# Ternary weights made by ScalarE alone, diagonals one by one, down weight loads in front of the chunks' loads

**Profiler page.** One profiled execution on the slowest core, in us unless ns is written; L12 is line 12 of the kernel. 1 busy time (PEld: TensorE's weight loads), 2 busy tenths in 40 slices (PEclk: granted clock), 3 DMA queues, 4 the chain that ended last, 5 costly groups with the idle time before them and its releaser, 6 DMA issues.

```text
span 955.2 us, 19508 instructions
## 1 busy us (share of the span) xinstructions
PE 813.2 (85%) x7717; PEld 442.4 (46%) x7789; DVE 725.5 (76%) x1657; ACT 502.5 (53%) x1001; POOL 541.6 (57%) x535
## 2 busy tenths in 40 slices
PE   5203678999899989999899989998999999998995
PEld 2102335554455445544555455544554455445552
DVE  4963649876888678877887698868877788779774
ACT  3304435565456555654656555655555555555563
POOL 4396534477436753676437744575367535764375
PEclk9655779999999999999999999999999999999999
DMA  8206300002100220012001200012002200120001
GB/s 322 67 0 243 113 1 2 1 1 99 35 2 1 68 68 1 2 58 76 2 2 34 80 23 1 1 67 68 2 1 68 68 1 2 34 100 2 1 7 39
DMA packets 20539, 42.07 MB, mean 44 GB/s; under 512 B 2736, under 2 KB 3408, under 8 KB 20064
## 3 DMA queue, kind: packets, MB, share of 16 engines
q1 hardware_dynamic: 20112, 39.94, 12.1%
q0 software_dynamic: 336, 0.88, 0.4%
HBM read 32.42 MB, written 8.39 MB: 43 GB/s over the span
## 4 chain that ended last, share of the span: by engine, by line
PE 57%; DVE 17%; ACT 9%; POOL 9%; DMA 4%; issue 3%; SPq 0%; POOLq 0%; DVEq 0%
PE bank L972 10%; PE bank L904 10%; PE bank L989 9%; PE bank L892 5%; PE bank L949 4%; PE bank L1005 4%; PE bank L978 3%; PE bank L969 3%; PE bank L961 2%; ACT area L548 2%; PE bank L930 2%; DMA xT<-in_x_T 2%; POOL area L359 2%; DVE area L803 2%; DVE area L799 1%
## 5 line engine op out<-in xcount | busy, mean ns | idle before, releaser
L409 POOL TENSOR_TENSOR area<-area,up_s 128x512 f32<-128x512 f32 (+1 forms) x96 | 111.6, 1167 | 118.1 <-DVE area L799 117.8
L413 POOL TENSOR_TENSOR area<-area 128x512 f32<-128x512 f32 (+1 forms) x96 | 111.3, 1163 | 21.0 <-DVE area L803 17.5
L904 PE MATMUL bank<-w_eff,xT 128*128 128x512 f32 x256 | 115.8, 598 | 2.6 <-DMA xT<-in_x_T 1.4
L972 PE MATMUL bank<-w_c,area 128*128 128x512 f32 x256 | 115.1, 592 | 0.0
L548 ACT ACTIVATE area<-area,small 128x512 f32<-128x512 f32 (+1 forms) x96 | 65.1, 678 | 73.7 <-DVE area L799 73.7
L989 PE MATMUL bank<-w_up,work_bf 128*128 128x512 bf16 (+1 forms) x376 | 89.8, 357 | 4.3 <-DVE area L803 3.5
L989 PE MATMUL bank<-w_gate,work_bf 128*128 128x512 bf16 (+1 forms) x360 | 85.0, 356 | 6.4 <-ACT work_bf L544 5.5
L803 DVE SCALAR_TENSOR_TENSOR area<-area,bank 128x512 f32<-128x512 f32 (+1 forms) x96 | 60.5, 630 | 32.9 <-ACT area L548 32.9
L1005 PE MATMUL bank<-w_down,area 128*128 128x512 bf16 (+1 forms) x344 | 80.8, 383 | 5.2 <-ACT area L557 4.7
L799 DVE TENSOR_TENSOR area<-bank,gate_s 128x512 f32<-128x512 f32 (+1 forms) x96 | 60.2, 628 | 31.3 <-PE bank L989 31.2
L390 POOL TENSOR_TENSOR area<-area 128x640 f32<-128x640 f32 x32 | 49.3, 1542 | 54.6 <-DVE area L721 54.6
(11 more groups left out here) (187 smaller groups left out, 1894.3 us busy)
## 6 DMA issues: line engine op xcount, KB each, us to landing
xT<-in_x_T SPq DMA_DIRECT2D x32, 256.0 KB, 2.8
xw<-in_x_tok SPq DMA_DIRECT2D x32, 256.0 KB, 2.9
out<-xw SPq DMA_DIRECT2D x32, 256.0 KB, 2.0
area<-in_ffn_wd SPq DMA_DIRECT2D x4, 688.0 KB, 6.4
xw<-in_ffn_wg SPq DMA_DIRECT2D x10, 256.0 KB, 4.0
xw<-in_ffn_wu SPq DMA_DIRECT2D x10, 256.0 KB, 4.9
area<-in_w_qkv SPq DMA_DIRECT2D x1, 1536.0 KB, 14.2
area<-in_w_cond SPq DMA_DIRECT2D x1, 1024.0 KB, 10.7
```

Of the source, the lines that this page charges most:

```text
L409: nc.gpsimd.tensor_tensor(hid_u[s][:, lo:hi], hid_g[s][:, lo:hi], up_s[:, lo:hi], ALU.mult).then_inc(hid_ok.sem[s], 1)
L413: nc.gpsimd.tensor_tensor(hid_u[s][:, lo:hi], hid_u[s][:, lo:hi], hid_t[s][:, lo:hi], ALU.mult).then_inc(hid_ok.sem[s], 1)
L904: last = MM(B[1][:, :], xT[s][:, c, :], w_eff[:, c, :], start=c == 0, stop=c == KC - 1)
L972: MM(B[0][:, :], x1T[s][:, c, :], w_c2[:, c, 0:D], start=c == 0, stop=False)
```

**Starting point.**

| what | before |
|---|---|
| time, median of 3 | 957.46 us |
| the profiled execution: its time / its span | 957.01 us / 955.2 us |
| TensorE matmul busy | 813.2 us (85%) |
| VectorE busy | 725.5 us (76%) |
| ScalarE busy | 502.5 us (53%) |
| GpSimd busy | 541.6 us (57%) |
| start of the first w_eff matmul of the token loop (L904) | 116.58 us |
| mean granted clock of TensorE | 0.952 |

**Computes.**

```python
# conditioning weight: codebook quantisation with a low-rank term
wg = (weight + lora_delta).reshape(O, I // GROUP, GROUP)
normalized = wg / exp(scale_log)
quantized = cb[searchsorted(thresholds, normalized)]
w_eff = ((quantized - normalized) + normalized) * scale + lora_delta
# attention weights (Wq, Wk, Wv, Wo): ternary, one scale for each matrix
scale = 1.0 / clip(mean(abs(w)), 1e-5, None)
q = clip(round(w * scale), -1.0, 1.0) / scale
# feed-forward weights (Wg, Wu: 1376 x 512; Wd: 512 x 1376): int8 by row
ws = maximum(max(abs(W), axis=1) / 127, 1e-8)
Wq = clip(round(W / ws), -127, 127)
# then, with these weights
x = x + attn(x @ w_eff.T)
x = x + ffn(cond2(x))          # cond2: linear plus gated experts of rank 16
```

**Modification.** GpSimd's two passes over the ternary weights are gone. ScalarE does all three: it scales, rounds by adding a large constant, and takes the sign of what is left when the constant is subtracted. ScalarE's scaling of the rope tables moves behind the gate and up chunks, and its column means of w_eff move behind the eviction of chunk 5. GpSimd's diagonal waits for VectorE's. VectorE normalises the codebook behind the addition of the low-rank term. The down weights 0 and 1 are issued before chunk 4, down 2 and 3 before and behind chunk 6.

```diff
+        less_magic = sb("less_magic", [P, 1])
...
-            for c in range(BUFS, FC):
+
+            def load_down(q):
+                sp.dma_start(d_f[q], d["ffn_wd"][q]).then_inc(ld_d[q], 16)
+
+            sp.wait_ge(w_eff_mid, 1)
+            load_down(0)
+            load_down(1)
+            load_rows(BUFS)
+            load_rows(BUFS + 1)
+            sp.wait_ge(cast_ready, 4)
+            load_down(2)
+            load_rows(BUFS + 2)
+            load_down(3)
+            for c in range(BUFS + 3, FC):
                 load_rows(c)
-                q = c - (FC - KC)
-                if q >= 0:
-                    if q < 2:
-                        sp.wait_ge(w_eff_mid, 1)
-                    else:
-                        sp.wait_ge(cast_ready, 4)
-                    sp.dma_start(d_f[q], d["ffn_wd"][q]).then_inc(ld_d[q], 16)
...
+            nc.gpsimd.memset(less_magic[:, :], -MAGIC)
...
             pool.wait_ge(prep, 2)
+            pool.wait_ge(diag_ok, 1)
             nc.gpsimd.tensor_tensor(diag2.rearrange("p (j n) -> p j n", n=P), rows(ident, KC * KC),
...
-            pool.wait_ge(ste_ok, 1)
-            for j, (src, _) in enumerate(ternary):
-                pool.wait_ge(tern_scale, j + 1)
-                nc.gpsimd.tensor_scalar(src, src, 1.0, MAGIC, ALU.min, ALU.add).then_inc(tern_round, 1)
-            for j, (src, dst) in enumerate(ternary):
-                pool.wait_ge(tern_round, j + 1)
-                nc.gpsimd.tensor_scalar(dst, src, MAGIC - 1.0, -MAGIC, ALU.max, ALU.add).then_inc(cast_ready, 1)
...
             act.wait_ge(w_stats, 1)
+            act.wait_ge(c_ready, 1)
             for j, (src, _) in enumerate(ternary):
                 A(src, src, ACT.Copy, scale=wrecip[:, j:j + 1]).then_inc(tern_scale, 1)
-            for tab in (cos_t, sin_t):
-                A(tab[:, 0:D], tab[:, 0:D], ACT.Copy, scale=wmean[:, 0:1])
-                last = A(tab[:, D:QK], tab[:, D:QK], ACT.Copy, scale=wmean[:, 1:2])
-            last.then_inc(tabs_ok, 1)
-            act.wait_ge(w_eff_mid, 1)
-            for c in range(KC):
-                A(norm[:, c * D:(c + 1) * D], w_eff[:, c, :], ACT.Copy, scale=-1.0 / D, accum_out=w_mean[:, c:c + 1]).then_inc(w_mean_ok, 1)
-
+            for j, (src, _) in enumerate(ternary):
+                act.wait_ge(tern_scale, j + 1)
+                A(src, src, ACT.Copy, bias=MAGIC).then_inc(tern_round, 1)
+            for j, (src, dst) in enumerate(ternary):
+                act.wait_ge(tern_round, j + 1)
+                A(dst, src, ACT.Sign, bias=less_magic[:, 0:1]).then_inc(cast_ready, 1)
             for c, n in enumerate(gu_rows):
                 act.wait_ge(f_T, c + 1)
...
                 last.then_inc(f_ev, 1)
+                if c == 5:
+                    act.wait_ge(w_eff_mid, 1)
+                    for i in range(KC):
+                        A(norm[:, i * D:(i + 1) * D], w_eff[:, i, :], ACT.Copy, scale=-1.0 / D, accum_out=w_mean[:, i:i + 1]).then_inc(w_mean_ok, 1)
+            for tab in (cos_t, sin_t):
+                A(tab[:, 0:D], tab[:, 0:D], ACT.Copy, scale=wmean[:, 0:1])
+                last = A(tab[:, D:QK], tab[:, D:QK], ACT.Copy, scale=wmean[:, 1:2])
+            last.then_inc(tabs_ok, 1)
...
-            dve.wait_ge(ld["cb"], 16)
-            step(V.tensor_reduce(cbx[:, 0:1], cbk[:, :], AX.X, ALU.max, apply_absolute_value=True))
-            step(V.tensor_scalar(cbx[:, 1:2], cbx[:, 0:1], 1e-8, None, ALU.max))
-            step(V.reciprocal(cbx[:, 2:3], cbx[:, 1:2]))
-            step(V.tensor_scalar(cbk[:, :], cbk[:, :], cbx[:, 2:3], None, ALU.mult))
-
             dve.wait_ge(delta_mm, 1)
             dve.wait_ge(ld["w"], 16)
...
             step(last)
+            dve.wait_ge(ld["cb"], 16)
+            step(V.tensor_reduce(cbx[:, 0:1], cbk[:, :], AX.X, ALU.max, apply_absolute_value=True))
+            step(V.tensor_scalar(cbx[:, 1:2], cbx[:, 0:1], 1e-8, None, ALU.max))
+            step(V.reciprocal(cbx[:, 2:3], cbx[:, 1:2]))
+            step(V.tensor_scalar(cbk[:, :], cbk[:, :], cbx[:, 2:3], None, ALU.mult))
```

**After the run.** New time over old: 0.9644, so faster.

The kernel takes 923.36 us after the change (median of 4 runs, 922.98 to 923.76) against 957.69 before in the same comparison: ratio 0.9644, 95% interval 0.9626 to 0.9661.

The account below looks back on a forecast made before the run. It took GpSimd's rounding and clamping to hold up the preparation before the TensorE-bound loop: 33.4 us at the first chunk plus 2.5 in the ring, 36, less half a microsecond: 957.46 - 35.5 = 922 us, range 916 to 928.

Parts of the forecast that it names:

- The main cause: Preparation before the tile loop: GpSimd's rounding and clamping, from 38.99 to 75.24 us, keep the feed-forward chunks waiting.
- GpSimd at the first chunk: Preparation: GpSimd starts scaling the first chunk (L368) at about 42 us instead of 75.34, 33.4 us gained.
- The separated diagonals: Start of preparation: VectorE's diagonal alone takes about 2.2 us instead of 5.58, everything up to the weight statistics 3.3 earlier.
- the w_eff sum: VectorE's L662 in preparation: without GpSimd's rounding beside it 2.29 us instead of 4.21, 1.9 us gained.
- ScalarE has the time: Preparation: ScalarE's two added passes take about 10.3 us, maybe a 1.28 table load, done by 44.5 to 46 us.
- The ring: Feed-forward chunks before the token loop: bounded by loads; the first two down loads now run before it, saving 2 to 3 us.
- The tail behind the last chunk: Between the last chunk and the token loop: keeps its roughly 19.7 us.
- The rope tables: Tail behind the last chunk: their 2.2 us of ScalarE work fit into its idle time there.
- The loop should merely shift: Token loop: TensorE busy 704.8 of 750 us, so the loop only starts earlier and keeps its length.
- collisions: Whole sum: half a microsecond taken off the gain of 36 us.

**Why the prediction was right, and which terms missed.**

**The main cause.** The kernel got 34.3 us faster (957.69 to 923.36) because GpSimd's rounding and clamping of the ternary weights, 36 us on the chain ahead of the feed-forward chunks, was taken off it. About 28 us of them kept the chunks waiting; the first 8 ran while VectorE was still at w_eff and the first chunk's scale. With these passes alone moved to ScalarE the kernel took 929.64 us, 27.2 less than the kernel before beside it; with everything else of the change and the passes left on GpSimd it took 952.48 us, 4.4 less. The prediction named this cause and gave 922 us, in a range of 916 to 928.

**GpSimd at the first chunk: 33.4 us forecast, 34.4 measured** (75.34 to 40.98). 28.0 us of it lie between VectorE's arrival at chunk 0 and GpSimd's; the other 6.3 us VectorE gained ahead of it, 45.58 to 39.26, where 5.2 were forecast. The separated diagonals cost 2.29 us on VectorE instead of 5.58, as forecast from the pair standing side by side in the trace, and the w_eff sum 2.29 instead of 4.21. The extra microsecond is mostly TensorE's broadcast of the diagonal, which took 5.39 us instead of 6.21; why isn't shown. With the diagonals side by side again, VectorE's took 5.58 us again and chunk 0 came 3.5 us later behind it. The Trainium skill's "SBUF — State Buffer", section "SBUF: two separate sides", calls the port pair of VectorE and GpSimd an exclusive lock held for the whole instruction; by that rule, the trace agrees for the diagonals: GpSimd's started first and took 3.61 us, and VectorE's ended 2.14 us behind it, about its own 2.29. It doesn't agree for the w_eff sum: its 4.21 us (41.45 to 45.66) lie wholly inside one GpSimd pass of 7.10 us (38.99 to 46.09). The sum was slowed and not held until the pass ended, and there the measurement decides.

**ScalarE has the time: right.** Two more passes like its scaling pass, 10.3 us, were forecast, and they took 9.9 us with no table load. ScalarE was ready 0.7 us ahead of the first eviction, and even 4.3 us of other work put between its ternary passes and that eviction changed nothing (922.57 us).

**The ring: a gain of 2.5 us forecast, 1.0 measured; this term was mis-sized.** The ring runs from GpSimd's first chunk to VectorE's last of the eleven gate and up chunks. The prediction took its length before, 21.6 us, and let the early down loads shorten it. Two things act. The early loads save 3.9 us: with the old order of loads in the changed kernel the ring took 24.4 us instead of 20.5 (it took 21.0 and 21.3 in two further traces with the early loads). But the ring that starts early is itself 2.2 to 2.8 us longer than before (23.8 us with only the ternary passes moved, 24.4 with only the loads put back). One microsecond of that is visible: before, VectorE had the scales of the first four chunks ready and GpSimd took them in 5.4 us, now it waits for each, 1.69 us apart, and chunk 7's load is issued 7.5 instead of 6.5 us after GpSimd's start. The variant whose GpSimd passes leave min and max out fits this: the old order of loads, an early start, but the first four chunks again taken in 5.4 us, and its ring took 22.9 us, between 21.6 and 23.8. The rest is in the loads themselves, and why they take longer wasn't found out.

**The tail behind the last chunk: 19.7 us forecast to stay, 19.5 measured.** The rope tables fit into ScalarE's idle time there.

**The loop should merely shift: missed by 2.0 us.** It took 840.6 us instead of 838.6. In eight traces of kernels with the same loop it took about 838.6 (once 837.4) or about 840.6, and the long ones differ by TensorE's granted clock: 0.61 to 0.63 instead of 0.96 to 1.00 in a busy stretch 20 to 24 us after its start, and 0.54 to 0.56 instead of 0.72 or 0.73 near its end. That the clock is the cause is argued from this match alone. In the middle of the loop the lag was only 0.5 to 1.1 us, and 1.2 us arose in its last 13. So the traced execution after the change lost 2 us in what wasn't touched. What decides between the two lengths wasn't tested, and with one trace for each kernel it may differ from one execution to the next; both lengths occur with early and with late starts.

The two misses, 1.5 us less in the ring and 2.0 us lost in the loop, were partly balanced by the 1.0 us more at the first chunk and the 0.5 us taken off for collisions. That the time came within 1.4 us of the forecast is in part this balance.

**What the prediction did not ask** is why GpSimd needed 36 us. It compared engines, and the reason is the operation: with min and max replaced by a multiplication, so that the weights aren't clamped and the result is another, GpSimd's passes took 11.8 us and the kernel 932.56 us, only 2.9 us more than with the passes on ScalarE. ScalarE's sign does the clamp's work at the price of a plain pass, 1987 ns for a tile of 128x2048, where GpSimd's max and add took 7080.

**What to carry to other kernels.**

An engine that sits in front of a pipeline of chunks holds up all of it; look in the chain for what it does before its first chunk, and for an idle engine that can do it by then. Before moving work, compare the cost for one column with other rows of the same engine: a pass at three to four times the usual cost points to its operation. Here leaving min and max out brought 24.3 of the 27.2 us that the move of the passes brought; a formula for GpSimd that clamps without them wasn't tried. When a stage moves forward, engines that had worked ahead during the old wait no longer have: take the new pace of the pipeline from its slowest step and not from its old length. The order of loads is then worth more, too: the same early loads took 0.6 us off the ring's old length while the chunks still started late, and 3.9 us when they started early.

**What the runs showed of the hardware.**

- GpSimd's tensor_scalar on 128x2048 f32 took 7080 to 7084 ns with min or max followed by add, and 1892 ns with multiply and add: 3.5 and 0.9 ns a column. The Trainium skill's "GPSIMD Engine Reference", section "Engine selection", has one-input work there at roughly line rate; the multiply and add agree, and the passes with min and max, 3.7 times slower, do not.
- A tiny VectorE operation can be held by a long GpSimd pass. Before the change, a tensor_scalar of two columns took 7.00 us instead of 0.17, and ended with GpSimd's pass over the ternary weights (56.95 and 56.92 us); the next such operation took 5.81 us and ended with the following pass (64.11 and 64.08). Both were off the chain. A sum of two 128x2048 tiles on VectorE was only slowed by such a pass, from 2.29 to 4.21 us, and ended before it (45.66 and 46.09). From the timeline before:

```profile
38.99 7.10 POOL L359 TENSOR_SCALAR area<-area 128x2048 f32<-128x2048 f32 x1 [25.68 <-DVE area L656]
41.45 4.21 DVE L662 TENSOR_TENSOR w_eff<-area 128x2048 f32<-128x2048 f32 x1
...
49.85 7.07 POOL L359 TENSOR_SCALAR area<-area 128x2048 f32<-128x2048 f32 x1
49.95 7.00 DVE L671 TENSOR_SCALAR col_s<-col_s 128x2 f32<-128x2 f32 x1
```

- The same token loop has two lengths in the eight traces, 2 us apart (about 838.6 and 840.6 us), and the granted clock of a few microseconds at either end differs with them.
